# An audio tower's attention rows: the steps' work dealt out anew, and half of the recency factors on GpSimd

## The diff under test

Heads 0, 1, 4 and 5 no longer get the two matmuls with `diag`. Instead ScalarE makes a table `factor = exp(LAMBDA * diag)` once, and GpSimd multiplies the two diagonal blocks (125 x 125 each) of the exponentials of such a head by it, in place (`near`); `weigh` waits for that. The other four heads keep their matmuls. Besides, most of the jobs of a row move to other steps on all engines: the first `weigh` and the turn of the second norm from step 4 to 5, the turn of the normed output from 5 to 6, the router from step 7 of row i-2 to step 3 of row i-3 (and with it one more iteration at the end), and the jobs of ScalarE, VectorE and GpSimd that belong to them; the DMA of the low parts is issued after that of the maxima. The core of the diff:

```diff
+BY_POOL = 2
...
-    for i in range(-3, B + 2):
+    for i in range(-3, B + 3):
...
+        factor = sb("factor", [D, NT, P])
...
+            def near(row, h):
+                pool.wait_ge(s_exp, row.count(NH, h + 1))
+                blocks = pt[0:P, h, :, :].rearrange("p a t -> p (a t)").rearrange("p (c i) -> p c i", i=P)[:, 0:4:3, :]
+                pool.tensor_tensor(blocks, blocks, factor[0:P, :, :], ALU.mult).then_inc(s_near, 1)
...
+                for h in range(NH):
+                    if h == 0 and begins_group(scan) and scan.group > 0:
+                        differences(scan.group)
+                    if i.exists and h % HG < BY_POOL:
+                        near(i, h)
+                    if h == 1 and begins_group(here) and here.group > 0:
+                        normed_low(here.group)
+                    if h == 1 and done.exists:
+                        deviation(done)
...
+            act.activation(factor[:], diag, ACT.Exp, scale=LAMBDA).then_inc(s_factor, 1)
...
-                    if h == 5 and i.exists:
-                        o_out(i, 0)
+                    if h == 6 and i.exists:
+                        o_out(i, 0)
...
-                    pe.matmul(dst, head(1, row, h, ROWS_ALL, t * P, P), head(0, row, h, ROWS_ALL, 0, T),
-                              start=True, stop=True)
-                    last = pe.matmul(dst[:, t * P:(t + 1) * P], identb[0:P, 0:P], diag[0:P, t, :],
-                                     start=False, stop=True, skip_group_check=True)
+                    last = pe.matmul(dst, head(1, row, h, ROWS_ALL, t * P, P), head(0, row, h, ROWS_ALL, 0, T),
+                                     start=True, stop=True)
+                    if h % HG >= BY_POOL:
+                        last = pe.matmul(dst[:, t * P:(t + 1) * P], identb[0:P, 0:P], diag[0:P, t, :],
+                                         start=False, stop=True, skip_group_check=True)
...
                 pe.wait_ge(s_exp, row.count(NH, HG * (g + 1)))
+                pe.wait_ge(s_near, row.count(2 * BY_POOL, BY_POOL * (g + 1)))
...
+                    if h == 3 and past.exists:
+                        router(past)
                     if h == 4 and old.exists:
                         turn_to_tokens(old)
-                    if h == 4 and i.exists:
+                    if h == 5 and i.exists:
                         weigh(i, 0)
-                    if h == 4 and done.exists:
+                    if h == 5 and done.exists:
                         turn_norm2(done)
-                    if h == 5 and old.exists:
+                    if h == 6 and old.exists:
                         turn_o(old)
...
                     if h == 7 and old.exists:
                         project(old)
-                    if h == 7 and done.exists:
-                        router(done)
```

More of the change, by code:

```diff
@@ L276, in attention_phase @@
             "x_normed_hi", "x_normed_lo", "x_parts"))
+        s_factor, s_near = sem("factors_ready"), sem("near_weighted")
         s_xqr = [sem(f"x_normed_rows{i}") for i in range(2)]
@@ L327, in max_rows, with stack_high @@
                              mxt[:]).then_inc(s_mrow[row.slot], 16)
-            def stack(row):
+            def stack_high(row):
                 sp.wait_ge(s_qkh, row.count())
@@ L336, in stack, with stack_low @@
                                  parts[:, part, :]).then_inc(s_stack[row.slot], 16)
+            def stack_low(row):
                 sp.wait_ge(s_qkl, row.count())
@@ L390, in iteration @@
                 if new.exists:
-                    stack(new)
+                    stack_high(new)
                 if nxt.exists:
                     max_rows(nxt)
+                if new.exists:
+                    stack_low(new)
                 if begins_group(here) and here.group > 0:
@@ L482, in _ @@
             last.then_inc(s_pv, 1)
+            def near(row, h):
+                pool.wait_ge(s_exp, row.count(NH, h + 1))
+                blocks = pt[0:P, h, :, :].rearrange("p a t -> p (a t)").rearrange("p (c i) -> p c i", i=P)[:, 0:4:3, :]
+                pool.tensor_tensor(blocks, blocks, factor[0:P, :, :], ALU.mult).then_inc(s_near, 1)
+            pool.wait_ge(s_factor, 1)
             def iteration(i):
                 scan, ahead, here, done = (i.plus(k) for k in (7, 6, 5, -2))
[L486 to L498, removed]
+                for h in range(NH):
[7 more added lines that the diff above has]
+                        deviation(done)
+                    if h == 1 and begins_group(ahead) and ahead.group > 0:
+                        deviation_of_inputs(ahead.group)
+                    if h == 2 and begins_group(here) and here.group > 0:
+                        parts_of_x(here.group)
+                    if h == 5 and begins_group(scan) and scan.group > 0:
+                        both_averages(scan.group)
+                    if h == 5 and i.exists and 1 <= i.u <= 4:
+                        split_piece(i.first // L, i.u - 1)
             run_pipeline(iteration)
@@ L539, in _ @@
             normed_high(0)
+            act.wait_ge(s_bf, 16)
+            act.activation(factor[:], diag, ACT.Exp, scale=LAMBDA).then_inc(s_factor, 1)
             act.wait_ge(s_pv, 4)
@@ L596, in iteration @@
             def iteration(i):
-                ahead, new, nxt, old, done = (i.plus(k) for k in (6, 3, 1, -1, -2))
+                ahead, here, new, nxt, old, done = (i.plus(k) for k in (6, 5, 3, 1, -1, -2))
                 for h in range(NH):
@@ L602, in iteration @@
                         qk_hi(new)
+                    if h == 1 and begins_group(here) and here.group > 0:
+                        normed_high(here.group)
                     if h == 2 and old.exists:
@@ L608, in iteration @@
                         max_out(nxt)
-                    if h == 3 and done.exists:
+                    if h == 4 and done.exists:
                         normed(done)
-                    if h == 4 and done.exists:
+                    if h == 5 and begins_group(ahead) and ahead.group > 0:
+                        rstd_wide(ahead.group)
+                    if h == 6 and i.exists:
+                        o_out(i, 0)
+                    if h == 6 and done.exists:
                         norm2_hi(done)
-                    if h == 4 and begins_group(ahead) and ahead.group > 0:
-                        rstd_wide(ahead.group)
-                    if h == 5 and old.exists:
+                    if h == 6 and old.exists:
                         o_turned_out(old)
-                    if h == 5 and i.exists:
-                        o_out(i, 0)
-                    if h == 7 and begins_group(ahead) and ahead.group > 0:
-                        normed_high(ahead.group)
                     if h == 7 and old.exists:
@@ L785, in iteration @@
             def iteration(i):
-                scan, ahead, new, mid, nxt, old, done = (i.plus(k) for k in (7, 6, 3, 2, 1, -1, -2))
+                scan, ahead, new, mid, nxt, old, done, past = (i.plus(k) for k in (7, 6, 3, 2, 1, -1, -2, -3))
                 scans = begins_group(scan) and scan.group > 0
@@ L794, in iteration @@
                         max_parts(nxt)
-                    if h == 0 and done.exists:
+                    if h == 1 and begins:
+                        spread_terms(ahead.group)
+                    if h == 1 and done.exists:
                         dve.wait_ge(s_h2, done.count())
                         stats(done, lambda t: h_all[0:P, done.u, t * D:(t + 1) * D], st2, s_st2)
-                    if h == 0 and begins:
-                        spread_terms(ahead.group)
-                    if h == 1 and done.exists:
+                    if h == 2 and begins:
+                        variance_out(ahead.group)
+                    if h == 2 and done.exists:
                         dve.wait_ge(s_st2, done.count(NT))
                         aggregate(done, st2, mv2, ve2, s_ag2, s_ve2)
-                    if h == 1 and new.exists:
+                    if h == 2 and scans:
+                        ends(scan.group)
+                        average_forward(scan.group)
+                    if h == 3 and new.exists:
                         low(new, parts[:, 0:4:3, :], ps_qk[:, 0:2 * T].rearrange("p (a t) -> p a t", a=2),
                             parts[:, 1:3, :], s_qkh, s_qkl)
[L806 to L811, removed]
+                    if h == 4 and past.exists:
+                        router_out(past)
                     if h == 4 and old.exists:
                         o_normed(old)
-                    if h == 4 and scans:
+                    if h == 5 and scans:
                         average_backward(scan.group)
-                    if h == 5 and done.exists:
+                    if h == 6 and done.exists:
                         low(done, xt_all[:, done.index, 1, :], ps_qk[:, 0:T], xt_all[:, done.index, 0, :],
                             s_x2h, s_x2l)
-                    if h == 6 and begins:
```

(24 more changed lines are left out.)

## What the kernel has to compute

```python
h = tok(x)                                  # x: [64, 32, 250]: differences, embedding, two running averages, linear
a = layernorm(h)                            # [64, 250, 128]
q, k, v = split(a @ w_qkv.T)                # 8 heads of 16
bias = where(pos <= 0, pos * log(0.9), 0)   # pos = key - query
p = softmax(q @ k.T / sqrt(16) + bias)
h = h + (p @ v) @ w_out.T + b_out
h = h + experts(layernorm(h))               # per row of the batch: router, top 2 of 8 experts, gelu layers 128 -> 512 -> 128
```

## Where the time went without the edit

| what | value |
|---|---|
| median of 3 runs | 1064.39 us (1064.35 to 1064.73) |
| profiled execution | 1064.38 us, its span 1062.2 us |
| busy: TensorE, VectorE, ScalarE, GpSimd | 94%, 82%, 71%, 18% |
| row maxima (L745, VectorE) | 512 of 672 ns |
| exponentials (L571, ScalarE) | 512 of 596 ns |
| transposed scores (L936, TensorE) | 1024 of 280 ns |
| distance term (L938, TensorE) | 1024 of 220 ns |

### Its profile

One profiled execution on the slowest core, in us unless ns is written; L12 is line 12 of the kernel. 1 busy time (PEld: TensorE's weight loads), 2 busy tenths in 40 slices (PEclk: granted clock), 3 DMA queues, 4 the chain that ended last, 5 costly groups with the idle time before them and its releaser, 6 DMA issues. The chain is left out here.

```text
span 1062.2 us, 29481 instructions
## 1 busy us (share of the span) xinstructions
PE 1002.8 (94%) x10088; PEld 821.1 (77%) x10088; DVE 867.6 (82%) x1979; ACT 750.1 (71%) x1839; POOL 188.4 (18%) x324
## 2 busy tenths in 40 slices
PE   3799999999999999999999999689999999999997
PEld 2577777777777777777777777368888888888886
DVE  6788888888888888888888886268888888888886
ACT  2277777777777777777777877357777777777775
POOL 4232232232231241241242121100000000000000
PEclk8599999999999999999999999779999999999999
DMA  2312322322322322322322221101111111111111
GB/s 51 95 50 78 89 57 75 89 60 73 91 59 75 90 60 73 89 62 73 86 63 75 79 68 32 36 5 48 48 50 48 46 47 49 50 48 46 47 50 40
DMA packets 115000, 65.03 MB, mean 61 GB/s; under 512 B 74632, under 2 KB 113808, under 8 KB 114860
## 3 DMA queue, kind: packets, MB, share of 16 engines
q1 hardware_dynamic: 114140, 62.94, 21.9%
q10 hardware_dynamic: 720, 0.20, 0.1%
HBM read 15.36 MB, written 16.38 MB: 30 GB/s over the span
## 5 line engine op out<-in xcount | busy, mean ns | idle before, releaser
L745 DVE TENSOR_REDUCE mx<-ps_s 125x2 f32<-125x500 f32 x512 | 333.1, 672 | 85.4 <-PE ps_s L911 83.4
L571 ACT ACTIVATE pt<-ps_st 125x500 f32<-125x500 f32 x512 | 296.7, 596 | 91.7 <-PE ps_st L938 89.7
L1146 ACT ACTIVATE hid<-ps_h,b_sel 128x250 f32<-128x250 f32 x512 | 198.1, 470 | 60.8 <-PE ps_h L1286 60.4
L936 PE MATMUL ps_st<-stacks 100*125 100x250 bf16 x1024 | 233.5, 280 | 1.0 <-ACT pt L571 0.3
L911 PE MATMUL ps_s<-stacks 96*125 96x250 bf16 x1024 | 201.0, 279 | 11.8 <-DVE mx L745 10.2
L938 PE MATMUL ps_st<-bf_consts 125*125 125x125 bf16 x1024 | 198.6, 220 | 0.0
L1286 PE MATMUL ps_h<-xt_all,ws 128*128 128x250 bf16 x1536 | 186.8, 271 | 0.0
L1296 PE MATMUL ps_e<-hid_h,ws 128*128 128x250 bf16 x1024 | 185.2, 270 | 0.2 <-DVE hid_l L1219 0.2
L936 PEld LDWEIGHTS ps_st<-stacks 100*125 100x125 bf16 x1024 | 140.2, 137 | 29.3 <-ACT pt L571 21.3
L1286 PEld LDWEIGHTS ps_h<-xt_all,ws 128*128 x1536 | 149.8, 98 | 16.0 <-issue 0.2
L1219 DVE TENSOR_TENSOR hid_l<-hid,hid_h 128x1000 bf16<-128x1000 f32 x128 | 153.7, 1201 | 4.5
(11 more groups left out here) (176 smaller groups left out, 1363.5 us busy)
## 6 DMA issues: line engine op xcount, KB each, us to landing
stacks<-parts SPq DMA_DIRECT2D x384, 62.5 KB, 2.6
h_rows<-h_all SPq DMA_DIRECT2D x64, 125.0 KB
h_ring<-h_rows SPq DMA_DIRECT2D x64, 125.0 KB
out_h<-out_sb SPq DMA_DIRECT2D x64, 125.0 KB
wf<-in_w SPq DMA_DIRECT2D x16, 256.0 KB, 3.4
xq_rows<-xq SPq DMA_DIRECT2D x48, 62.5 KB
xe_rows<-xe SPq DMA_DIRECT2D x48, 62.5 KB, 2.4
x_raw<-in_x SPq DMA_DIRECT2D x16, 125.0 KB, 3.6
```

The costliest lines, as they stand in the source:

```text
L571: act.activation(pt[0:P, h, :, :].rearrange("p a t -> p (a t)"), ps_st[h % 2][0:P, 0:NT * T], ACT.Exp, scale=LAMBDA).then_inc(s_exp, 1)
L745: dve.tensor_reduce(mx[0:P, h * NT:(h + 1) * NT], ps_s[h % 2][0:P, 0:NT * T].rearrange("p (a t) -> p a t", a=NT), AX_X, ALU.max).then_inc( ...
L936: pe.matmul(dst, head(1, row, h, ROWS_ALL, t * P, P), head(0, row, h, ROWS_ALL, 0, T), start=True, stop=True)
L1146: last = act.activation(hid[:, k, c, :], ps_h[2 * k + half][:, j * T:(j + 1) * T], ACT.Gelu, bias=b1_sel[:, c, k, b:b + 1])
```

## Expected

With no engine full in attention, the order of TensorE's list was taken to set the pace. 1064 us less 30 (distance matmuls) and 13 (new order), plus 8 (waits for VectorE) and 1 (extra iteration), gave 1030 us, range 1006 to 1050.

## On the chip

The kernel now needs 7.2% more time.

The changed kernel takes 1140.23 us, the median of 4 runs from 1135.23 to 1147.53. That is 1.0717 times the time before, with a 95% interval of 1.0654 to 1.078, so about 76 us slower. The profiled execution has a span of 1135.5 us against 1062.2.

What follows compares the result with a forecast made beforehand.

Steps and rivals of the forecast that it cites:

- the expert phase keeps its time: Expert phase after 700 us: its instructions are unchanged, so its 360 us stay.
- The new order puts at least a step between most jobs and what they need: Attention rows: saves part of the 0.41 us and of other gaps, 0.2 us a row, 13 us.
- VectorE was only some 15% under the row: Attention rows: VectorE's 8.45 us of work stay, so part of the gain becomes waits for it; 8 us taken off.
- The 0.41 us before the turn of the second norm: Step 4 of a row: TensorE stands 0.41 us there, a gap the new order should partly save.
- A distance matmul was priced at 0.06 us: TensorE in attention: eight fewer save 0.48 us a row, about 30 us in 64 rows, if all counts.
- The way to the other side that was named: GpSimd stands behind the deviation, both sums wait 0.6 us for factors: 46 us more, 1110 us; chance of slower 0.09.
- the estimated 0.6: GpSimd in attention: four multiplications of about 0.6 us each, 2.4 us on top of 26.5 in 100, which it can hold.

## Review

### Why the prediction was wrong

The prediction was 1030 us, faster by 34; measured were 1140.23 us, slower by 76. The main cause is the new dealing of the steps: it put four jobs of VectorE and ScalarE behind other work of those engines, so that TensorE, which needs their results next, stood and waited. The steps are the places of a row's jobs in each engine's list; the change moved most jobs to other steps and, for half of the heads, put a multiplication on GpSimd (the factor) in the place of two matmuls (the distance matmuls). With the new dealing alone, and no factors on GpSimd, the kernel took 1137.57 us. When the copy of the router's product was made two places earlier on VectorE, the changed kernel fell to 1108.68 us; with the copy of the turned output first among ScalarE's copies, to 1081.54; and with the spread terms and the variance of the next group back in steps 0 and 1, to 1037.5. These three moves, each on top of the one before, take back 31.5, 27.1 and 44.0 us, more than the whole loss, and nothing of the change is given up but the places of four short jobs. Without the factors on GpSimd the same three moves took the time from 1137.57 to 1046.27 us, so it is not the factors that they mend.

In what follows the long row is the one in four that prepares the next four, and a plain row is one without such work.

Point by point:

- That the expert phase keeps its time was right: 360 us before and after.
- "The new order puts at least a step between most jobs and what they need" was the step that failed. It was worth 13 us of gain in the sum, and it brought the loss. The router's product was issued in step 3, copied out in step 4 and its bank needed in step 5, which looks like room; but a step is a place in each engine's list and not a time. In one row of the changed kernel's trace VectorE worked without a gap from 401.28 to 406.55 us, and the copy of 0.17 us came about 1.9 us after the last router matmul was issued. TensorE's wait for it was 24.2 us in 400, or 0.67 us a row at 11 us a row. The turned output, copied last of three in ScalarE's step 6, cost a further 0.5 us of waiting. That the new dealing as such could gain was right: with the four jobs in front and no factors on GpSimd the kernel took 1046.27 us, 18 less than before, and with the factors too 1037.5 us. That this lies near the forecast is in part luck: the order gave 18 us and the factors 8.8, where the sum had 13 and 30, less 8 for both.
- The prediction noted that VectorE was only some 15% under the row, and took 8 us off for it. That was the right engine and the wrong form: a list that is nearly full makes each result late by what stands ahead of it, and what counts is whether another engine waits for that very result.
- The 0.41 us before the turn of the second norm, taken as a wait that the new order would shorten, is no wait of TensorE: the line is one of weight loads, and the matmuls of `weigh` run on through the gap. In the kernel before they start at 407.32 and take 1.04 us, to 408.36, and the turn begins at 408.29. The gap stands behind `weigh` in the changed kernel just so (407.83, 0.41), and is 0.81 us where the clock is at half (401.93, in the trace with both copies earlier).
- A distance matmul was priced at 0.06 us by the spacing of starts, and eight a row at 30 us, if all of it counted. The price is that of TensorE's time and not of the row's. With the old dealing, the factors on GpSimd freed it, and TensorE's waits for the row maxima rose from 5.9 to 24.5 us in 400, so the plain row stayed at 9.35 us against 9.33. With the four jobs in front, the kernel with the factors on GpSimd was 8.8 us faster than the one without.
- The way to the other side that was named, sums that wait for GpSimd's factors, did not occur: the second factor was ready 3.45 us before the first sum began. GpSimd was busy for half of the time and had room, at 0.67 us a multiplication against the estimated 0.6. What GpSimd did do was not in the prediction: short instructions of VectorE took longer beside it, the cast of the row maxima 0.50 us instead of 0.17. With the old dealing and the factors on GpSimd the kernel took 1082.46 us, 18 us more than before; in that loss is the granted clock that fell behind the waits; what the held instructions and the new order of GpSimd's own list have in it wasn't told apart.
- The clock was left out. Before, it was full all through the steady rows. In the changed kernel's profiled execution three long rows took 15.06 us instead of 12.41, some 8 us together. With the router's copy earlier it was ten long rows and 26 us, so that the move, which at the full clock saves 3.07 us in four rows (43.72 - 40.65), some 46 us in 60, brought only 31.5. With both copies earlier, seven rows were longer than 11.88 us for this reason, by 20.6 us together, and they vanished with the two waits of about 1 us in such a row. The 44 us of that last move are thus some 21 us of clock, and some 23 us from the long rows at the full clock (39.25 - 37.7 us in four rows, fifteen times).

The Trainium skill has the fall of the clock on the page "TensorE: Matmul & The Clock Gate", section "HAM oscillation — how this bites in real kernels": in a loop that waits for data each time round, the engine can come back to each round at half rate. This case agrees in part, in an attention loop that waits for another engine: with both copies earlier the granted clock was 0.50 behind waits of 0.94 and 0.88 us, but only in seven of the fifteen long rows.

What stays open: the runs moved the two terms of the group together, so the share of each is not known, and the copy of the turned output was not moved by itself. How much of the 18 us with the old dealing and the factors on GpSimd comes from VectorE's held instructions, from the new order of GpSimd's list, and from the clock, was not separated; for the clock there is an estimate, eight rows longer by 1.56 us, which make 12.5 us.

### What to carry to other kernels

When engines run fixed lists, don't count steps between a job and its reader: look up, in the trace, when the engine that makes the result will get to it, and put short results that another engine needs next ahead of long ones that nobody waits for; here the move of a copy of 0.17 us was worth 31.5 us. The time that an instruction takes on an engine is gained only where that engine isn't already waiting in the same row, so price a removal by the waits that it would uncover: here eight matmuls a row were worth next to nothing while TensorE waited for the four jobs, and 0.14 us a row when it no longer did, not the 0.48 us of their spacing. A wait that comes back in every fourth row can cost twice, if TensorE's clock falls behind it.

### What the hardware showed beyond that

VectorE's cast of the row maxima (125 x 16, float32 to bfloat16, all in on-chip memory) took 0.17 us in the new dealing with no factors on GpSimd, and 0.50 us in the changed kernel, where it began 0.20 us after a GpSimd multiplication and ended 0.03 us after its end (402.49 and 402.46). The same befell a VectorE instruction on 125 x 2 elements (0.87 us instead of 0.17). The row maxima, which read the scores' banks, kept their 0.67 us beside GpSimd. The Trainium skill, page "SBUF — State Buffer", section "Who interferes with whom", states that the two engines share a pair of ports and that, where both want it, one of them is blocked for the other's whole instruction, and that casts can be caught by this and reductions never; the trace agrees in both.
